# The first group's 88 leading maxima blocks made inside the first stage's last three chunks

## The edit

The 88 leading blocks of the first group are made in chunks 5, 6 and 7 of the first stage: after each unit from the fifth on TensorE makes two block products, and VectorE reduces them behind the unit's split. The blocks have two PSUM banks of their own, and the units share the six others. The group's loads are issued in chunk 4 between the stores of the second attention's parts, and the blocks' first product waits for all of them. The maxima tile and the blocks' semaphores outlive the stage. The second stage makes the maxima from block 88 on.

```diff
+PAIRS = GH // 2
+CHUNKS = tuple(reversed(range(S // CH)))
+M_TILES = (12, 13, 14, 15, 8, 9, 0, 10, 11, 1, 4, 5, 2, 6, 7, 3)
+ROW_BLOCKS = [(2 * pr + half, t, c) for t in M_TILES for pr in range(PAIRS) for c in range(t // TPC + 1) for half in range(2)]
+MAXIMA_ENDS = [max(n for n, (h, t, c) in enumerate(ROW_BLOCKS) if t // TPC == q) for q in CHUNKS]
+LEAD = 88
+
+
...
+def maxima_product(pe, const, qs, ks, slot, bank, n):
+
+    h, t, c = ROW_BLOCKS[n]
+    width = min(CH, (t + 1) * P - c * CH)
+    rows = slice(h % 2 * HALF, h % 2 * HALF + PAIR_ROWS)
+    diagonal = c == t // TPC
+    ins = pe.matmul(bank[:, 0:width], qs[rows, slot, h // 2, t * P:(t + 1) * P],
+                    ks[rows, slot, h // 2, c * CH:c * CH + width], start=True, stop=not diagonal)
+    if diagonal:
+        ins = masked(pe, const, bank[:, width - P:width], h % 2, "later_row")
+    return ins
+
+
+def maximum_of(dve, rowmax, slot, bank, n):
+
+    h, t, c = ROW_BLOCKS[n]
+    width = min(CH, (t + 1) * P - c * CH)
+    return dve.tensor_reduce(rowmax[:, slot, h % 2 * PAIRS + h // 2, t, c:c + 1], bank[:, 0:width], AX.X, ALU.max)
+
+
...
-    FIRST_LOAD = NCH // B + 1
+    LOAD_IN, MAXIMA_FROM = NCH // B, NCH // B + 1
+    UNIT_BANKS, M_BANK, M_BANKS, STRIDE = 6, 6, 2, 2
+    M_UNITS = [(c, k) for c in range(MAXIMA_FROM, NCH) for k in (*range(5, UNITS), UNITS, UNITS + 1, UNITS + 2)]
+    M_AT = {(c + k // UNITS, k % UNITS): range(n * STRIDE, min((n + 1) * STRIDE, LEAD))
+            for n, (c, k) in enumerate(M_UNITS)}
+    BEHIND = {(c, k): range(n * STRIDE, min((n + 1) * STRIDE, LEAD)) for n, (c, k) in enumerate(M_UNITS)}
+    assert len(M_UNITS) * STRIDE >= LEAD
...
+        def m_bank(n):
+            return banks[:, M_BANK + n % M_BANKS]
 
...
+                        if c == LOAD_IN and a == 1:
+                            if r == NQK // 2:
+                                for before in range(NQK // 2):
+                                    sp.wait_ge(parts_stored[before], 16 * PARTS * (NCH // B))
+                                sp.wait_ge(v_stored[0], 16 * (NCH // B))
+                            for n in range(3 * (r - NQK // 2), 3 * (r - NQK // 2 + 1)):
+                                load_piece(sp, 0, n, (q_dram, k_dram, v_dram), keep)
                 for a in (1, 0):
                     group = a * B * HG + b * HG
                     sp.wait_ge(copied, unit(c, (V_FFN, V_LOW)[a] + 1))
                     sp.dma_start(v_dram[a, b, :, cc * TPC:(cc + 1) * TPC, :], vt[:, a]).then_inc(v_stored[a], 16)
-                if c == FIRST_LOAD:
-                    for r in range(NQK // 2):
-                        sp.wait_ge(parts_stored[r], 16 * PARTS * (NCH // B))
-                    sp.wait_ge(v_stored[0], 16 * (NCH // B))
-                    for n in range(PIECES):
+                if c == LOAD_IN:
+                    for n in range(12, PIECES):
                         load_piece(sp, 0, n, (q_dram, k_dram, v_dram), keep)
...
-                src = banks[:, QK[r] % 8, :]
+                src = banks[:, QK[r] % UNIT_BANKS, :]
...
+            def maxima(c, k):
+                for n in BEHIND.get((c, k), ()):
+                    dve.wait_ge(m_ready, n + 1)
+                    maximum_of(dve, rowmax, 0, m_bank(n), n).then_inc(m_used, 1)
+
+            def chunk(i, u, more, between=False):
 
                 for r in range(NQK):
                     if more and r == FIRST_NORM:
@@ -267,16 +324,21 @@
                     if more and r == SECOND_NORM:
                         second_norm(i, u + 1)
                     split(i, u, r)
+                    if between:
+                        maxima(i * 2 + u, QK[r])
+                if between:
+                    for k in range(QK[-1] + 1, UNITS + 3):
+                        maxima(i * 2 + u, k)
 
             first_norm(0, 0)
             second_norm(0, 0)
-            with dve.Fori(0, NCH // 2 - 1) as i:
+            with dve.Fori(0, NCH // 4) as i:
                 for u in range(2):
                     chunk(i, u, True)
-            chunk(NCH // 2 - 1, 0, True)
-            chunk(NCH // 2 - 1, 1, False)
+            for c in range(NCH // 2, NCH):
+                chunk(c // 2, c % 2, c + 1 < NCH, c >= MAXIMA_FROM)
...
+            def chunk(i, u, between=False):
+                c = i * 2 + u
+                for k in range(UNITS):
+                    bank = banks[:, k % UNIT_BANKS, :]
+
+                    same = k >= UNIT_BANKS
+                    before = k - UNIT_BANKS if same else max(j for j in range(UNITS) if j % UNIT_BANKS == k)
+                    if before in QK:
+                        pe.wait_ge(lo_ready, c * NQK + (QK.index(before) + 1 + (RING if same else RING - NQK)))
+                    else:
+                        pe.wait_ge(copied, unit(c, before) if same else unit(c, before - UNITS))
...
+                    last.then_inc(unit_ready, 1)
+                    if between:
+                        maxima(c, k)
+
+            def maxima(c, k):
+                for n in M_AT.get((c, k), ()):
+                    if n == 0:
+                        pe.wait_ge(swapped, 16 * 4)
+                        pe.wait_ge(loaded[0], 16 * PIECES)
+                    if n >= M_BANKS:
+                        pe.wait_ge(m_used, n - M_BANKS + 1)
+                    maxima_product(pe, const, qs, ks, 0, m_bank(n), n).then_inc(m_ready, 1)
+
+            with pe.Fori(0, NCH // 4) as i:
                 for u in range(2):
...
+                    chunk(i, u)
+            for c in range(NCH // 2, NCH):
+                chunk(c // 2, c % 2, c >= MAXIMA_FROM)
+            for k in range(3):
+                maxima(NCH, k)
...
-LEAD, TURN_AFTER = 88, 8
+TURN_AFTER = 8
...
-                    elif what == "M":
-                        h, t, c = ROW_BLOCKS[n]
-                        width = min(CH, (t + 1) * P - c * CH)
+                    elif what == "M" and NM * group + n >= LEAD:
                         if n == 0:
                             pe.wait_ge(loaded[slot], LOADS * (group // SLOTS + 1))
-                        rows = slice(h % 2 * HALF, h % 2 * HALF + PAIR_ROWS)
-                        bank, diagonal = room(("M", NM * group + n)), c == t // TPC
-                        ins = pe.matmul(bank[:, 0:width], qs[rows, slot, h // 2, t * P:(t + 1) * P],
-                                        ks[rows, slot, h // 2, c * CH:c * CH + width], start=True, stop=not diagonal)
-                        if diagonal:
-                            ins = masked(bank[:, width - P:width], h % 2, "later_row")
-                        ins.then_inc(m_ready, 1)
+                        bank = room(("M", NM * group + n))
+                        maxima_product(pe, const, qs, ks, slot, bank, n).then_inc(m_ready, 1)
...
                     if what == "M":
-                        h, t, c = ROW_BLOCKS[n]
-                        width = min(CH, (t + 1) * P - c * CH)
-                        out = rowmax[:, group % SLOTS, h % 2 * PAIRS + h // 2, t, c:c + 1]
-                        scores = m_banks[:, place[("M", NM * group + n)] % MRING, 0:width]
-                        dve.wait_ge(m_ready, NM * group + n + 1)
-                        dve.tensor_reduce(out, scores, AX.X, ALU.max).then_inc(m_used, 1)
+                        if NM * group + n >= LEAD:
+                            dve.wait_ge(m_ready, NM * group + n + 1)
+                            maximum_of(dve, rowmax, group % SLOTS, m_banks[:, place[("M", NM * group + n)] % MRING], n)\
+                                .then_inc(m_used, 1)
                         if n in MAXIMA_ENDS:
-                            turn, q = NQ * group + MAXIMA_ENDS.index(n), t // TPC
+                            turn, q = NQ * group + MAXIMA_ENDS.index(n), CHUNKS[MAXIMA_ENDS.index(n)]
...
+            rowmax = early.enter_context(nc.sbuf_tensor("rowmax", [P, SLOTS, GH, S // P, S // CH], F32))
+            m_ready, m_used = (early.enter_context(nc.semaphore(n)) for n in ("m_ready", "m_used"))
+            held = (qs, ks, v_in, loaded, rowmax, m_ready, m_used)
+            stage_a(nc, x, w, (xn_dram, q_dram, k_dram, v_dram), const, held)
+            stage_b(nc, (q_dram, k_dram, v_dram, ctx_dram, rec_dram), const, (held, last))
```

More of the change, by code:

```diff
@@ L63, in load_piece @@
     q_dram, k_dram, v_dram = drams
-    qs, ks, v_in, loaded = keep
+    qs, ks, v_in, loaded = keep[:4]
     slot, half, place = g % SLOTS, n // 6, n // 2 % 3
@@ L74, in load_piece, with masked @@
         queue.dma_start(v_in[:, slot, tiles], values[:, tiles]).then_inc(loaded[slot], 16)
+PAIRS = GH // 2
[4 more added lines that the diff above has]
+LEAD = 88
+def masked(pe, const, bank, half, name):
+    rows = slice(half * HALF, (half + 1) * HALF)
+    for j in range(2):
+        mask = name if j == half else name + "_swapped"
+        ins = pe.matmul(bank[:, j * HALF:(j + 1) * HALF], const[mask][rows, :],
+                        const["identb"][rows, rows], start=False, stop=j == 1)
+    return ins
```

(93 more changed lines are left out.)

## What the kernel has to compute

```python
B, S, D, H, E, F = 2, 2048, 256, 16, 16, 1024            # 4096 tokens, heads of 16
xn = layernorm(x)
c = xn @ W_down                                          # 64 wide, for q and for k, v
q, k, v = c_q @ W_uq, c_kv @ W_uk, c_kv @ W_uv           # first attention
hn = layernorm(xn) * ln1_w + ln1_b
q2, k2, v2 = hn @ q_w + q_b, hn @ k_w + k_b, hn @ v_w + v_b   # second attention
att = softmax(causal(q @ k.T / 4)) @ v                   # per head; the same for q2, k2, v2
...                                                      # router, top 2 of 16 experts, gelu, combine
```

## Baseline

| what | value |
|---|---|
| median of 3 runs | 2376.5 us |
| profiled execution, its own time | 2387.14 us |
| its span in the profile | 2385.4 us |
| TensorE (PE) busy | 2250.2 us, 94% |
| VectorE (DVE) busy | 1880.5 us, 79% |
| ScalarE (ACT) busy | 1512.0 us, 63% |
| GpSimd (POOL) busy | 493.9 us, 21% |
| moved by the transfers | 203.78 MB |

### Profiler output for the unedited kernel

The page is one execution under the profiler, slowest core; times in us unless marked ns, Lnnn a source line. Parts: engine busy times, 40 slices in busy tenths (PEclk is TensorE's granted clock), DMA queues, the critical chain, the costliest instruction groups (busy, mean ns, idle before and its releaser), DMA issues. The chain is left out here.

```text
span 2385.4 us, 47376 instructions
## 1 busy us (share of the span) xinstructions
PE 2250.2 (94%) x18025; PEld 1344.2 (56%) x18025; DVE 1880.5 (79%) x3723; ACT 1512.0 (63%) x3190; POOL 493.9 (21%) x405
## 2 busy tenths in 40 slices
PE   7996999999999999999999999999996797999997
PEld 4553554545545545455455454544534676999997
DVE  5535899998998999989989999899814896666664
ACT  4541578787787787877877878778761212545443
POOL 0001000120120201201101001001004304777775
PEclk9996799999999999999999999999976798999999
DMA  7995405335254263352542533516015544445541
GB/s 231 293 236 185 55 10 74 46 47 64 34 68 56 30 74 45 49 64 31 72 54 31 74 44 50 64 29 74 3 20 165 157 156 116 111 110 123 126 118 31
DMA packets 145220, 203.78 MB, mean 85 GB/s; under 512 B 61226, under 2 KB 108032, under 8 KB 136704
## 3 DMA queue, kind: packets, MB, share of 16 engines
q1 hardware_dynamic: 132736, 191.11, 40.9%
q0 software_dynamic: 12288, 10.05, 3.5%
HBM read 134.24 MB, written 71.83 MB: 86 GB/s over the span
## 5 line engine op out<-in xcount | busy, mean ns | idle before, releaser
L738 DVE TENSOR_REDUCE rowmax<-m_banks 128x1 f32<-128x512 f32 (+3 forms) x2560 | 1377.5, 602 | 134.5 <-PE m_banks L665 82.5
L706 ACT ACTIVATE probs<-s_banks 128x512 f32<-128x512 f32 (+3 forms) x2560 | 1182.6, 540 | 329.9 <-PE s_banks L653 161.5
L653 PE MATMUL s_banks<-qs,ks 50*128 50x512 f32 (+3 forms) x2560 | 855.1, 435 | 8.2 <-ACT probs L706 5.0
L665 PE MATMUL m_banks<-ks,qs 48*128 48x512 f32 (+3 forms) x2560 | 829.7, 432 | 22.8 <-PEq L88 15.3
L653 PEld LDWEIGHTS s_banks<-qs,ks 50*128 50x128 f32 x2560 | 411.4, 187 | 390.5 <-ACT probs L706 371.2
L686 PE MATMUL v_bank<-probs,vs 128*32 128x512 f32 (+3 forms) x5120 | 611.4, 550 | 0.3
L665 PEld LDWEIGHTS m_banks<-ks,qs 48*128 48x128 f32 x2560 | 422.4, 189 | 229.4 <-DVE rowmax L738 183.4
L599 POOL CAST nparts<-negmax 128x16 fp32r<-128x16 f32 x64 | 12.6, 197 | 1174.6 <-DVE negmax L744 1174.6
L1485 PE MATMUL e_banks<-w_parts,hid_parts 128*128 128x256 f32 x1536 | 192.3, 287 | 1.7 <-DVE hid_parts L1404 1.4
L625 PE MATMUL m_banks<-c_identb,c_later_row 64*128 64x64 bf16 x1024 | 192.7, 198 | 0.0
L625 PE MATMUL m_banks<-c_identb,c_later_row_swapped 64*128 64x64 bf16 x1024 | 192.3, 197 | 0.0
(11 more groups left out here) (186 smaller groups left out, 1868.3 us busy)
## 6 DMA issues: line engine op xcount, KB each, us to landing
w<-in_L_ffn_fc_w SPq DMA_DIRECT2D x32, 1024.0 KB, 5.6
qs<-q_scratch SPq DMA_DIRECT2D x96, 256.0 KB, 8.4
ks<-k_scratch SPq DMA_DIRECT2D x96, 256.0 KB, 10.1
q_scratch<-parts SPq DMA_DIRECT2D x64, 256.0 KB, 4.4
k_scratch<-parts SPq DMA_DIRECT2D x64, 256.0 KB, 4.4
v_scratch<-vt SPq DMA_DIRECT2D x16, 512.0 KB, 7.7
v_in<-v_scratch SPq DMA_DIRECT2D x32, 256.0 KB, 11.1
qs<-mrows SPq DMA_DIRECT2D x512, 2.0 KB
```

What stands on the lines that cost most here:

```text
L653: ins = pe.matmul(bank, ks[rows, slot, h // 2, k * P:(k + 1) * P], qs[rows, slot, h // 2, q * CH + first:(q + 1) * CH], start=True, stop=n ...
L665: ins = pe.matmul(bank[:, 0:width], qs[rows, slot, h // 2, t * P:(t + 1) * P], ks[rows, slot, h // 2, c * CH:c * CH + width], start=True, ...
L706: act.activation(probs[:, n % PR, 0:width], s_banks[:, (NS * group + n) % SRING, 0:width], ACT.Exp, scale=SCALE).then_inc(p_ready, 1)
L738: dve.tensor_reduce(out, scores, AX.X, ALU.max).then_inc(m_used, 1)
```

## On the chip

Change in run time: +0.91%.

| | before | changed |
|---|---|---|
| median | 2376.1 us (8 runs) | 2397.8 us (8 runs, 2387.95 to 2414.95) |
| ratio | | 1.0091, 95% interval 1.0064 to 1.0118 |
| profiled execution, its span | 2385.4 us | 2395.5 us |
| second stage opens | 211.23 us | 258.15 us |
| first score product | 257.90 us | 271.84 us |

The kernel became 0.9% slower. The prologue of 46.7 us is gone from the second stage, but that stage opens 46.9 us later, and 13.7 us pass from its opening to the first score product. That product comes 13.9 us later than before.

A forecast was written before the change was run, and what follows sets the result against it. TensorE and transfers bound the first stage, VectorE the prologue. From 152 us, 27 + 33 + 30 and 7 open the second stage near 249; 15 us in the open put the first score near 264, 6 later: 2383 us, range 2362 to 2408.

The forecast's parts named there:

- three places: Where most of the prologue's 46.7 us was to come back: load, first-stage chunks, and the second stage's work the prologue hid.
- The wait for the load: First stage: load lands near 152 us, TensorE wants it near 128 and stands still for some 23 us.
- The chunks: First stage: TensorE's and VectorE's work would fit into about 30 us, but with two banks a chunk takes 33 us.
- 27 + 33 + 37 us: First stage from 152 us: chunks of 27, 33 and 30 us, plus 7 for tail and last stores; opening near 249.
- The reason given for the coupling: First-stage chunks: with two banks each product pair waits for reductions standing behind a split, so 33 us instead of about 30.
- The opened head: Second stage's start: GpSimd's fills and widening, 6.2 us, and the first maxima's way to the scores come into the open, 15 us.
- Six banks for the units cost nothing: First stage: the units having six banks costs nothing in the steady chunk's order.

## Review

### Why the prediction was right, and where it was wrong

The prediction said that little would change, because most of the 46.7 us prologue would come back in three places, and gave 2383 us in a range of 2362 to 2408. The kernel took 2397.8 us, inside that range and within 1%, but slower by three times the forecast amount (0.9% against 0.3%), and the step on the chunks failed.

The main cause of the slowdown: putting the 88 blocks (a product and a row maximum each) into the first stage's last three chunks (5, 6 and 7) lengthens it by 55.3 us, more than the 33.0 us by which the way from the second stage's opening to its first score product gets shorter. Without any blocks, but with the load in chunk 4 and six banks for the units, the second stage opened at 202.87 us; with the 88 products at 218.29; with the reductions too at 235.66; with the wait for the load, as changed, at 258.15. The second stage then needs 13.7 us to its first score product instead of 46.7. The earlier load and the six banks together give 8.4 us back (202.87 against 211.23). Sum: 55.3 less 33.0 less 8.4 is 13.9, the measured shift of the first score product (257.90 to 271.84 us). The openings are those of one profiled execution each.

- **The wait for the load**, forecast at 23 us with the landing near 152: right. TensorE stood still for 25.10 us and the load landed at 149.1, in other kernels with the same wait at up to 152.5. Without the wait the stage opened 22.5 us earlier, and the way from the first block to the opening hardly changed (108.1 us against 109.0). It is the largest single piece: worked out from these numbers, without it the first score product would have come 9 us earlier than before instead of 14 us later.
- **The chunks**, "I take 33 us": this is the step that failed, and in it the overlap of the two engines. From the first block's product to the opening the prediction had 27 + 33 + 37 us, 97 in all; measured were 31.2 + 38.7 + 39.1, 109.0 in all. It took TensorE's and VectorE's work to fit into some 30 us side by side and added 3 for waiting in chunk 6, nothing in chunk 7. Both engines' work was sized well: TensorE with products alone took 29.8 us for a chunk, and VectorE was busy 28.9 us in chunk 6, where 28 was reckoned. Together they took 38 to 39. In the last chunk, at a granted clock of 1.00 in all three kernels, no blocks took 21.5 us, products alone 29.8 and products with reductions 38.1: of the 19.3 us by which VectorE's busy time grew, 11 ran beside TensorE's work and 8.3 came on top. These 8.3 stand at the block products, whose records grew from 7.9 to 13.1 us with 2.7 us of idle time before them; TensorE's weight loads for them stood 11.0 us behind reductions in that chunk, while VectorE was busy 25.06 of 38.11 us.
- **The reason given for the coupling**, that a pair of products waits because the reductions stand behind a split (VectorE's own work on a unit of the chunk): mostly wrong. With the reductions put ahead of the splits only 2.6 us of 109.0 went away, up to 6 by an estimate that allows for that kernel's lower clock. Nor is it the clock that falls during the wait for the load: without the wait, at a mean granted clock of 0.94 instead of 0.78, the rest of chunk 5 took 28.8 us instead of 31.2, and the last chunk is long at 1.00. (The kernel with products added to keep TensorE busy through the wait does not decide this: they ended 4.5 us too early, and the clock behind the wait was at 0.50 for 6 us.) In chunk 6 the clock fell to 0.50 behind a gap of 2.04 us of TensorE, for some 3 us in the changed kernel and some 10 in the reordered one; two products of a unit at that clock took 2.07 us instead of 1.12. What is left as the likely reason is that two banks let TensorE run only one pair of blocks ahead. That was not tried with more banks, and is argued, not shown.
- **The opened head**, forecast at 15 us: 13.7 measured. Its split was wrong: with the first maxima ahead of GpSimd's fills only 2.5 us went away, since the queue issues eight transfers of ones for 5.02 us before the eight rows of maxima, another 5.02.
- **Six banks for the units cost nothing**: right, and better than that. A chunk went from 21.39 to 20.52 us; the wait of 0.77 us at a chunk's start, for ScalarE to empty the last unit's bank, is gone.
- **Not foreseen**: what the earlier load does without any blocks. The stores behind it held TensorE up, so that chunks 5 and 6 took 25.8 and 28.6 us instead of 20.5, and TensorE's last transpose came at 195.4 us, as before the change (195.6). But the last stores were through sooner: the second stage opened 7.5 us behind that transpose instead of 15.7. That kernel took 0.997 (0.9943 to 0.9997) of before.
- **What stays open**: the medians differ by 21.7 us, the first score product of the two traces by 13.9. Kernels with the same wait opened at 258.1 to 263.5 us, in part because the load landed at 149.1 to 152.5, and the end of the second stage varies by up to 16 us between the profiled executions. The profiled execution of before took 11.0 us more than its median (2387.14 against 2376.1), that of the changed kernel 0.6 less; no trace shows a median execution of before, so where the other 8 us lie stays open.

The Trainium skill, in Perfetto Trace Analysis (Optimizing Tensor Performance, Matmuls), advises to rotate independent products through different PSUM banks, so that emptying one overlaps the next; by that advice two banks for blocks that VectorE empties at about 0.64 us each are the place to look, and the 11.0 us of waiting behind reductions in one chunk agree with it.

### What to carry to other kernels

A serial prologue is moved into another stage for nothing only where the engines there wait anyway and the data are there: compare its length with what the host stage grows by, measured with the blocks' parts put in one at a time (here 15.4, 17.4 and 22.5 us for a prologue of 46.7). Work of two engines that fits side by side by its sums need not do so where each step of one waits for the other through a few buffers: here TensorE's 29.8 us and VectorE's 25.1 took 38.1 together. And look at what the prologue was hiding, fills, small transfers and their issue time, since it comes into the open when the prologue goes.

### What the runs showed of the hardware that was not expected

The end of the second stage runs at the lower of TensorE's two clock levels (1.2 instead of 2.4 GHz) for stretches that differ between the profiled executions. There VectorE has nothing left to do, and TensorE is recorded as busy. The same columns again, first before the change, then the kernel without the wait, whose stage stands some 24 us later:

```profile
1760.00:1780.00 20.00, 19.84 (x101) 6.82 (x93) 0.00 (x0) 12.15 (x27) 0.00 (x0) 0.50 0.09 16
1780.00:1800.00 20.00, 19.97 (x118) 8.41 (x114) 0.00 (x0) 9.94 (x26) 0.00 (x0) 0.50 0.00 1
```

```profile
1780.00:1800.00 20.00, 19.36 (x138) 7.62 (x137) 0.00 (x0) 16.02 (x36) 1.95 (x1) 0.91 0.20 27
```

From the start of GpSimd's last multiplication of the second stage to its first work of the next, 52.2 us passed in the profiled execution of before, 46.4 in the changed one and 36.7 in the one without the wait. So spans of single executions are compared stage by stage here. TensorE: Matmul & The Clock Gate in the Trainium skill (Part 1) says that the array's clock is gated down when TensorE has been idle; the wait for the load agrees with it (no work and 0.50 from 131 to 149 us), while in this tail the clock is at 0.50 with TensorE recorded busy for 19.84 of 20 us.
